# Mixture-of-experts layer of a perceiver kernel: transposed first product, weights fetched by row tile, results accumulated into the output by indirect transfers

### What does this kernel compute?

```python
def _L1_ffn_ref(x, gate_w, w1, w2):      # w1: 8 x 256 x 1024, w2: 8 x 1024 x 256
    gate_logits = jnp.einsum('bnd,de->bne', x, gate_w)
    gate_probs = jax.nn.softmax(gate_logits, axis=-1)
    top_k_probs, top_k_idx = jax.lax.top_k(gate_probs, 2)
    top_k_weights = top_k_probs / jnp.sum(top_k_probs, axis=-1, keepdims=True)
    comb = jnp.sum(jax.nn.one_hot(top_k_idx, E, dtype=x.dtype) * top_k_weights[..., None], axis=2)
    h = jax.nn.gelu(jnp.einsum('bnd,edf->benf', x, w1))
    expert_out = jnp.einsum('benf,efd->bend', h, w2)
    return jnp.einsum('bne,bend->bnd', comb, expert_out)
...
x = x + _L1_ffn_ref(_layernorm(x, axis=-1), L1_ffn_gate_w, L1_ffn_w1, L1_ffn_w2)
```

### What was edited?

The rows of the HBM buffer get two more elements, the token's weight for that expert and its number; the pad rows carry the number 2048. So the router writes two copies of the normalised tokens (the second made by ScalarE), computes the weights ahead of the row numbers, and stores x to the output before the experts begin. The router's loops and the experts' loop are unrolled. Of the experts' weights only w2 is resident; for each of now 39 row tiles SyncE reads the tile's expert and fetches its w1 (1 MB) into one of three buffers. H takes the 128x128 blocks of w1 as the stationary operand and the turned tile, 128 columns, as the moving one, so that the hidden layer comes out turned: the eight transposes and their copies are gone, and gelu writes the operand of Y. VectorE scales the result rows by their weights, and GpSimd adds them to the output with one accumulating indirect transfer for each tile, which drops rows out of bounds; each waits for the one before. The combining stage is gone.

```diff
+def pairs_in_turn(head, tail, tail_first=False):
+
+
+    for u in range(PAIRS_OF_TILES + 1):
+        if u and tail_first:
+            tail(u - 1, (u - 1) % 2)
+        if u < PAIRS_OF_TILES:
+            head(u, u % 2)
+        if u and not tail_first:
+            tail(u - 1, (u - 1) % 2)
...
-ROW_TILES = -(-((CHOSEN * TOKENS + MOE * (P - 1)) // P) // 2) * 2
+ROW_TILES = (CHOSEN * TOKENS + MOE * (P - 1)) // P
 ROWS = ROW_TILES * P
+WEIGHT_AT, TOKEN_AT, ROW = DIM, DIM + 1, DIM + 2
 
...
-        zeros = st.sb("zeros", [P, DIM])
-        xn = [st.sb(f"xn{i}", [P, PAIR, DIM]) for i in range(2)]
+        zeros = st.sb("zeros", [P, ROW])
         xnT = [st.sb(f"xnT{i}", [P, PAIR, KC, P]) for i in range(2)]
-        xn_all = st.sb("xn_all", [P, TILES, DIM])
+        copies = [st.sb(f"copy{n}", [P, TILES, ROW]) for n in range(CHOSEN)]
+        token, weight = st.sb("token", [P, TILES]), st.sb("weight", [P, CHOSEN, TILES])
+        slots = st.sb("slots", [P, CHOSEN, TILES], U32)
         probs, one, two, score, both, count, count2, place = (
             st.sb(n, [P, TILES, MOE]) for n in ("probs", "one", "two", "score", "both", "count", "count2", "place"))
...
+                sp.dma_start(token[:], a["token"]).then_inc(s_w, 16)
+                sp.wait_ge(s_zero, 2)
 
                 sp.dma_start(rows.rearrange("(t p) d -> p t d", p=P),
-                             zeros[:, :].unsqueeze(1).to_broadcast([P, ROW_TILES, DIM])).then_inc(s_zeroed, 16)
-                sp.wait_ge(s_w, 64)
+                             zeros[:, :].unsqueeze(1).to_broadcast([P, ROW_TILES, ROW])).then_inc(s_zeroed, 16)
+                sp.dma_start(out.rearrange("(t p) d -> p t d", p=P), res.x[:]).then_inc(s_begun, 16)
+                sp.wait_ge(s_w, 80)
                 sp.wait_ge(s_zeroed, 16)
+                sp.wait_ge(s_begun, 16)
 
             @block.tensor
...
+                    nc.scalar.activation(pair_of(copies[1], u)[:, :, 0:DIM], pair_of(copies[0], u)[:, :, 0:DIM],
+                                         ACT.Copy).then_inc(s_copied, 1)
...
+                pool.wait_ge(s_copied, PAIRS_OF_TILES)
 
                 for n in range(CHOSEN):
                     pool.wait_ge(s_slots, n + 1)
                     for t in range(TILES):
-                        pool.indirect_dma_start(rows, bass.IndirectOffsetOnAxis(res.slots[:, n, t:t + 1], 0),
-                                                xn_all[:, t, :],
+                        pool.indirect_dma_start(rows, bass.IndirectOffsetOnAxis(slots[:, n, t:t + 1], 0),
+                                                copies[n][:, t, :],
                                                 None).then_inc(s_scattered, 16)
                 pool.wait_ge(s_scattered, 16 * CHOSEN * TILES)
...
-                    if not isinstance(u, int) or u > 1:
-                        dve.wait_ge(s_turn, u - 1)
                     for j in range(PAIR):
-                        ins = nc.vector.tensor_scalar(xn[p][:, j, :], pair_rows(res.x, u, j),
+                        ins = nc.vector.tensor_scalar(pair_rows(copies[0], u, j)[:, 0:DIM], pair_rows(res.x, u, j),
                                                       pair_rows(res.mean_var, u, j)[:, 0:1], pair_rows(res.rstd, u, j),
                                                       ALU.subtract, ALU.mult)
                     ins.then_inc(s_xn, 1)
-                    dve.wait_ge(s_xn, u + 1)
-                    nc.vector.tensor_copy(pair_of(xn_all, u), xn[p][:, :, :])
 
...
+                for n, chosen in enumerate((one, two)):
+                    dve_step(nc.vector.tensor_tensor(score[:], probs[:], chosen[:], ALU.mult))
+                    dve_step(nc.vector.tensor_reduce(weight[:, n, :], score[:], AX.X, ALU.add))
+                dve_step(nc.vector.tensor_tensor(peak[:], weight[:, 0, :], weight[:, 1, :], ALU.add))
+                dve_step(nc.vector.reciprocal(peak[:], peak[:]))
+                for n in range(CHOSEN):
+                    dve_step(nc.vector.tensor_tensor(copies[n][:, :, WEIGHT_AT], weight[:, n, :], peak[:], ALU.mult))
+                    dve_step(nc.vector.tensor_copy(copies[n][:, :, TOKEN_AT], token[:]))
...
-                    nc.vector.tensor_copy(res.slots[:, n, :], slot[:]).then_inc(s_slots, 1)
+                    nc.vector.tensor_copy(slots[:, n, :], slot[:]).then_inc(s_slots, 1)
                     dve.wait_ge(s_slots, n + 1)
-
-                for n, chosen in enumerate((one, two)):
-                    dve_step(nc.vector.tensor_tensor(score[:], probs[:], chosen[:], ALU.mult))
-                    dve_step(nc.vector.tensor_reduce(res.weight[:, n, :], score[:], AX.X, ALU.add))
-                dve_step(nc.vector.tensor_tensor(peak[:], res.weight[:, 0, :], res.weight[:, 1, :], ALU.add))
-                dve_step(nc.vector.reciprocal(peak[:], peak[:]))
-                for n in range(CHOSEN):
-                    dve_step(nc.vector.tensor_tensor(res.weight[:, n, :], res.weight[:, n, :], peak[:], ALU.mult))
...
-MOE_ORDER = ["X1", "G0", "H1", "Y0"]
-
-
-def moe_experts(nc, res, rows, outs):
+EXPERT_WEIGHTS = 3
+
+
+def moe_experts(nc, res, a, rows, out):
+
+
 
     with ExitStack() as ctx:
         st = Stage(nc, ctx, "moe")
-        xs = [st.sb(f"xs{i}", [P, DIM]) for i in range(2)]
-        y = [st.sb(f"y{i}", [P, DIM]) for i in range(2)]
-        xsT, hidden, hiddenT = st.sb("xsT", [P, KC, P]), st.sb("hidden", [P, HIDDEN]), st.sb("hiddenT", [P, FC, P])
-        x_ps, y_ps = st.ps("x"), st.ps("y")
-        h_ps, g_ps = ([st.ps(f"{n}{i}") for i in range(2)] for n in ("h", "g"))
-        s_turn, s_xsT, s_h, s_hidden = (st.sem(n) for n in ("turn", "xsT", "h", "hidden"))
-        s_g, s_hiddenT, s_y, s_y_sb = (st.sem(n) for n in ("g", "hiddenT", "y", "y_sb"))
-        s_xs, s_stored = ([st.sem(f"{n}{i}") for i in range(2)] for n in ("xs", "stored"))
-
-        def loop(eng, step):
-            def body(j, p, last=False):
-                for what in MOE_ORDER:
-                    ahead = int(what[1])
-                    if not (ahead and last):
-                        step(j + ahead, (p + ahead) % 2, what[0])
-
-            for what in MOE_ORDER:
-                if what[1] == "1":
-                    step(0, 0, what[0])
-
-            body(0, 0)
-            body(1, 1)
-            with eng.Fori(1, ROW_TILES // 2 - 1) as i:
-                body(2 * i, 0)
-                body(2 * i + 1, 1)
-            body(ROW_TILES - 2, 0)
-            body(ROW_TILES - 1, 1, last=True)
+        xs, y, hiddenT = ([st.sb(f"{n}{i}", shape) for i in range(2)]
+                          for n, shape in (("xs", [P, ROW]), ("y", [P, DIM]), ("hiddenT", [P, FC, P])))
+        w1 = [st.sb(f"w1_{i}", [P, KC, HIDDEN]) for i in range(EXPERT_WEIGHTS)]
+        xsT = [st.sb(f"xsT{i}", [P, KC, P]) for i in range(2)]
+        weight, token = st.sb("weight", [P, ROW_TILES]), st.sb("token", [P, ROW_TILES], U32)
+        x_ps = st.ps("x")
+        h_ps, y_ps = ([st.ps(f"{n}{i}") for i in range(2)] for n in ("h", "y"))
+        s_turn, s_xsT, s_h, s_hiddenT, s_y, s_y_sb = (st.sem(n) for n in ("turn", "xsT", "h", "hiddenT", "y", "y_sb"))
+        s_xs, s_tags, s_added = [st.sem(f"xs{i}") for i in range(2)], st.sem("tags"), st.sem("added")
+        s_w1 = [st.sem(f"w1_{i}") for i in range(EXPERT_WEIGHTS)]
+
+        def owner(eng, j):
+
+            return eng.value_load(res.owner[0:1, j:j + 1], min_val=0, max_val=MOE - 1)
 
         with nc.Block() as block:
             @block.sync
             def _(sp):
                 source = rows.rearrange("(t p) d -> t p d", p=P)
-                target = outs.rearrange("(t p) d -> t p d", p=P)
-
-                def one_tile(m, j):
-                    return m[j] if isinstance(j, int) else m[bass.ds(j, 1)].rearrange("a p d -> (a p) d")
-
-                def load(j, p):
-                    sp.dma_start(xs[p][:, :], one_tile(source, j)).then_inc(s_xs[p], 16)
-
-                def store(j, p):
-                    sp.dma_start(one_tile(target, j), y[p][:, :]).then_inc(s_stored[p], 16)
-
-                for j in range(2):
-                    load(j, j)
-                with sp.Fori(0, ROW_TILES // 2 - 1) as i:
-                    for p in range(2):
-                        j = 2 * i + p
-                        ahead, now, done = sp.snap(j + 2), sp.snap(j), sp.snap(j + 1)
-                        sp.wait_ge(s_turn, done)
-                        load(ahead, p)
-                        sp.wait_ge(s_y_sb, done)
-                        store(now, p)
-                for j in (ROW_TILES - 2, ROW_TILES - 1):
-                    sp.wait_ge(s_y_sb, j + 1)
-                    store(j, j % 2)
-                for p in range(2):
-                    sp.wait_ge(s_stored[p], 16 * (ROW_TILES // 2))
+                weights = a["L1_ffn_w1"].rearrange("e (k p) f -> e p k f", p=P)
+
+                def load(j):
+                    after(sp, s_turn, j - 1)
+                    after(sp, s_tags, 2 * (j - 1))
```

(254 more changed lines are left out.)

### What did one profiled run look like?

How to read it: one execution, slowest core, us unless ns; L and a number is a source line. 1 busy time by engine, 2 the same in 40 slices (tenths; PEclk the granted TensorE clock), 3 DMA queues, 4 the chain that set the end, 5 groups by cost and what they waited for, 6 DMA issues and landing times. The chain is left out here.

```text
span 2034.5 us, 44343 instructions
## 1 busy us (share of the span) xinstructions
PE 1754.1 (86%) x16840; PEld 1236.3 (61%) x16841; DVE 1068.0 (52%) x2766; ACT 589.3 (29%) x1378; POOL 258.0 (13%) x328
## 2 busy tenths in 40 slices
PE   4999997699995499999999979999976249999990
PEld 2777765599984455555555537777755227677660
DVE  3666666466754356666666646666656302222223
ACT  2555554244431200000000025555543011111110
POOL 1101010255550000000000011101100320000005
PEclk9999999699998599999999989999987569999995
DMA  3101110500000000000000011101426110100104
GB/s 103 33 24 31 33 45 3 165 3 3 4 3 7 24 5 0 0 0 0 0 0 0 0 32 33 34 22 33 188 72 201 39 57 31 36 31 31 36 26 126
DMA packets 56368, 77.06 MB, mean 38 GB/s; under 512 B 6672, under 2 KB 40848, under 8 KB 56208
## 3 DMA queue, kind: packets, MB, share of 16 engines
q1 hardware_dynamic: 53136, 66.39, 10.4%
q0 software_dynamic: 3072, 8.39, 1.3%
HBM read 57.99 MB, written 16.78 MB: 37 GB/s over the span
## 5 line engine op out<-in xcount | busy, mean ns | idle before, releaser
L1240 PE MATMUL switch_m_ps<-switch_held_wqkv,switch_xnT 128*128 128x384 f32 x1024 | 358.7, 488 | 1.0 <-ACT switch_xnT L1280 1.0
L1240 PEld LDWEIGHTS switch_m_ps<-switch_held_wqkv,switch_xnT 128*128 128x128 f32 x1024 | 189.6, 191 | 140.0 <-issue 45.0
L1319 DVE SCALAR_TENSOR_TENSOR switch_qkv<-switch_m_ps,held_route,switch_qkv 128x384 f32<-128x384 f32 x240 | 148.2, 617 | 115.4 <-PE switch_m_ps L1240 114.8
L1786 PE MATMUL moe_h_ps<-moe_held_w,moe_xsT 128*128 x320 | 149.2, 610 | 0.8 <-ACT moe_xsT L1822 0.6
L373 PE MATMUL x_turn_ps<-res_ident,x_probs 128*128 128x128 f32 x1024 | 142.8, 275 | 4.5 <-DVE x_probsT L511 2.4
L1804 PE MATMUL moe_y_ps<-moe_held_w,moe_hiddenT 128*128 x640 | 144.8, 379 | 1.0 <-DVE moe_hiddenT L1840 1.0
L1845 DVE COPY moe_y<-moe_y_ps 128x256 f32<-128x256 f32 x40 | 17.0, 425 | 243.7 <-PE moe_y_ps L1804 243.7
L1804 PEld LDWEIGHTS moe_y_ps<-moe_held_w,moe_hiddenT 128*128 128x128 f32 x640 | 121.5, 190 | 34.4 <-issue 19.9
L1345 DVE SCALAR_TENSOR_TENSOR res_x<-switch_o_ps,held_route,res_x 128x256 f32 (+1 forms) x256 | 123.8, 484 | 34.8 <-PE switch_o_ps L1267 19.7
L373 PEld LDWEIGHTS x_turn_ps<-res_ident,x_probs 128*128 128x128 f32 x1024 | 118.0, 141 | 32.4 <-issue 19.8
L345 PE MATMUL x_stage_ps<-x_ctxT,x_weights_wk 128*128 128x512 f32 x256 | 130.8, 635 | 7.7 <-ACT x_queries L421 3.0
(11 more groups left out here) (275 smaller groups left out, 2644.7 us busy)
## 6 DMA issues: line engine op xcount, KB each, us to landing
x_ctxT<-in_ctx_T SPq DMA_DIRECT2D x32, 512.0 KB, 3.7
moe_held_w<-in_L_ffn_w SPq DMA_DIRECT2D x2, 8192.0 KB, 26.3
rows<-gate_zeros SPq DMA_DIRECT2D x1, 5120.0 KB, 16.6
moe_xs<-rows SPq DMA_DIRECT2D x40, 128.0 KB, 2.0
outs<-moe_y SPq DMA_DIRECT2D x40, 128.0 KB, 1.7
res_x<-in_x SPq DMA_DIRECT2D x2, 1024.0 KB, 6.7
switch_held_wo<-in_L_ffn_o_proj SPq DMA_DIRECT2D x1, 2048.0 KB, 17.9
out<-res_x SPq DMA_DIRECT2D x4, 512.0 KB, 3.4
```

The costliest lines, as they stand in the source:

```text
L1240: mm = nc.tensor.matmul(m_ps[e % M_BANKS][:, 0:3 * FFN_HEAD], xnT[p][:, k, :], wqkv[:, e, k, :], start=k == 0, stop=k == KC - 1)
L1319: ins = nc.vector.scalar_tensor_tensor(qkv[p][:, :], product, weight, qkv[p][:, :], ALU.mult, ALU.add)
L1786: mm = nc.tensor.matmul(h_ps[n][:, :], xsT[:, k, :], res.w1[:, bass.ds(e * KC + k, 1), n * 512:(n + 1) * 512].rearrange("p a f -> p (a f)" ...
```

### How fast was the old version?

| | |
|---|---|
| time, median of 3 (lowest, highest) | 2036.88 us (2034.97, 2037.85) |
| profiled execution: its own time, its span | 2036.28 us, 2034.5 us |
| TensorE matmul busy over the span | 1754.1 us (86%) |
| experts stage, 1665 to 1981 us: TensorE busy, granted clock, mean DMA share | 314.89 of 316 us, 1.00, 0.10 |
| from the first gather, 1987.03 us, to the end: TensorE, GpSimd, VectorE busy | 0, 30.30 and 15.53 of 47.47 us |
| router's 32 scatters: first and last begin | 1606.78 us, 1646.32 us |
| first load of a row tile issued, first transpose | 1652.69 us, 1655.53 us |

### What was predicted before the run?

TensorE was taken to bound the experts stage, GpSimd's gathers the combining stage. 2036.9 - 31 (transposes) - 8 (fortieth tile) - 46 (combining) + 3 (first w1 fetch) + 3 (router) = 1958 us, range 1945 to 1985 us.

### Did it help?

Faster: a run takes 3.7% less time than it did.

The changed kernel takes 1961.92 us, the median of four runs (1959.35 to 1964.82); the kernel before took 2035.93 us in its four. The ratio is 0.9634, 95% interval 0.962 to 0.9648: 74 us less. The profiled execution has a span of 1957.1 us, against 2034.5 us, and the other three runs spans of 1958.1 to 1962.7 us.

A forecast was written before the change was run, and what follows sets the result against it.

The forecast's parts named there:

- The transposes: Experts stage: without eight transposes (0.87 us), with H at 3.56 us, a tile falls 0.80 us; 31 us less over 39 tiles.
- The fortieth tile: Experts stage: 39 row tiles instead of 40, worth 8 us less.
- The combining stage: Kernel's end: 50.9 us after the last result copy become an estimated 5 us (issue, accumulating transfer, closing barrier); 46 us less.
- The first fetch of w1: Experts stage's start: 1 MB of w1, fetched only once its expert is known, adds some 3.3 us once.
- The router: Router: weights computed ahead of the row numbers, the wait for one more constant and longer rows add about 3 us.
- The way to slower: Experts loop: chained accumulating transfers, behind w1 in the queues, make a tile 9.9 us, the time 2063 us; slower at 0.05.

### Why was the prediction right, and the one term that was too large?

The forecast was 1958 us, by 31 us for the transposes, 8 us for one row tile fewer and 46 us for the combining stage, less 3 us each for the first fetch of w1 and for the router. Measured: 1961.92 us against 2035.93 us, 74 us less (the two profiled executions lie 77 us apart). The main causes of the gain are two: the combining stage, with TensorE idle and GpSimd issuing 32 gathers, is gone (with it put back alone the changed kernel took 2001.93 us, 40.0 us more), and the eight transposes of each row tile are gone (with the first product's old form put back alone it took 1992.68 us, 30.8 us more). That the forecast came within 4 us is in part luck: the combining stage gave 5 us less than forecast, but the router cost 2 us less, and some 4 us that the forecast had not named were won in the experts stage's first and last tiles.

- **The transposes, forecast 31 us.** Right in size. The forecast took them at 0.87 us a tile, and the price of the narrow first product at 0.07 us, read from another stage's eight f32 matmuls of 128 columns, each with its weight load, which pass in 0.89 us. Here 32 of them took 3.57 us, against 3.49 us for the eight wide ones. A tile fell from 8.03 to 7.24 us, and 39 x 0.79 is 31 us. Not all of it is the form: with the old form put back alone a tile took 7.98 us, since in the unrolled loop the wide form takes 3.43 us. So the form gives 0.74 us a tile, 29 us, and unrolling 0.05 us, 2 us. The run with the old form back lost 2 us more ahead of its first result (19.7 us from the first transposes to the first scaled result, against 17.2 us).

- **Unrolling, taken at nothing.** The loops were unrolled in the same change. The kernel before with its experts loop unrolled and 39 row tiles took 2028.87 us, 6.4 us less than its 2035.24 us, with a tile at 7.98 us in place of 8.03 us. So unrolling isn't what makes the shorter tile; it gives 2 us in all.

- **The fortieth tile, forecast 8 us.** That run's time prices it at 6.4 us together with the unrolling (5 to 9 us by the interval). In its trace the results of the stage take 10.0 us less from the first to the last, 8 us for the tile and 2 us for unrolling.

- **The combining stage, forecast 46 us, was the mis-sized term.** The 50.9 us from the last result to the end were read rightly; what takes their place was put at 5 us and is 9.7 us in the trace, so 41.2 us were won (40.0 us by the run with the stage put back). The forecast counted one issue, one landing and the closing. Two things were missing, a small one and a large one. The small one: the last add waits for the one before it, because without a first product between them the last two results are ready 3.5 us apart (1943.46 and 1946.92 us), while the add before, though it moves only 0.03 MB, takes 3.9 us from issue to issue (1944.73 to 1948.64 us). That costs 0.5 us: the last add is issued 1.24 us behind its result, the one before it 0.79 us. The large one is the closing. The last add, which has next to no row to write, lands at 1951.3 us, no packet is seen from 1951 us until the last microsecond, and the span ends at 1957.1 us. Before, where the last work was SyncE's store, its packets ran until 2033 us and the span ended 1.5 us later. The timeline doesn't tell what the 5.8 us are, and no run was made for them; that stays open.

- **The first fetch of w1, forecast 3 us.** Near in size: the first product begins 5.07 us behind the first transposes, where it began 1.24 us behind them, so 3.8 us. The forecast took 1 MB at the rate of the 8 MB load, 3.3 us; a fetch has a median landing of 4.9 us. The wait that ended last was not the fetch itself but the second tile's rows queued behind it, which TensorE turns ahead of the first product: the fetch landed at some 1662.7 us, the rows at 1663.0 us. The Trainium skill, in "DMA: Bandwidth & Descriptors", section "Anatomy of one DMA — SWDGE (gpsimd) path", fits a DMA by 2.0 us plus its bytes at 436 GB/s, for transfers that GpSimd issues; by that, an estimate of 4.4 us for 1 MB, near the 4.9 us measured on SyncE's queue. No later fetch shows in the time: with w1 fetched for the first three row tiles alone the kernel took 1962.72 us.

- **The router, forecast 3 us.** From the router's first DMA issue to the first transposes of the experts stage 98.76 us pass instead of 97.75 us, so 1 us more. The traces differ by another 1.9 us ahead of it, which is within what the runs of one kernel differ by (spans 1957.1 to 1962.7 us). The weights computed ahead of the row numbers are ten short VectorE steps, 2.66 us from 1600.13 to 1602.79 us, and partly lie where VectorE had waited 1.31 us for TensorE's counts.

- **A gain the forecast had not named.** From the first product to the last scaled result the stage shrank by 43 us, 326.85 to 283.90 us. Thirty-nine steady tiles give 31 us and the dropped one 8 us; the last 4 us lie in the first and last tiles, 3.4 us of them between the first product and the first result (15.5 us before, 12.1 us after). The clock goes with it: before, the first tile's product took 6.55 us in place of 3.5, at a mean granted clock of 0.53; after, its first half took 3.1 us at 0.63, and each later half 1.8 us at 1.00. How much of the 3.4 us is the clock's and how much the new order of the tiles was not separated.

- **The way to slower, a chain of adds of 9.9 us a tile, did not come about.** The median landing of an add is 3.8 us, so reading and writing back cost 1.0 us over the plain gather's 2.8 us and not another 2.8 us; 0.6 us of it are GpSimd's own longer work at the issue (1.56 against 0.95 us). In the loop it waits for VectorE's result, never for the add before it. But the queueing that the forecast put into it is real. With each tile added twice the kernel took 2126.76 us; the add of each pair that met a fetch of w1 took 6.8 us to landing, the other one 3.6 to 3.8 us. With the fetches left out as well, both took 3.7 us, with 4.5 us from the one issue to the next (1852.62 to 1857.14 us), and the time was 2037.6 us. So the margin is smaller than these 4.5 us against a tile's 7.24 us suggest: an estimate for an add that meets a fetch, 6.8 us and 0.7 us of issue, is 7.5 us, more than a tile. In the changed kernel the fetch is issued some 3 us before the add (1702.88 and 1705.86 us, 1796.70 and 1800.05 us), and with its 4.9 us it is mostly through when the add's packets start.

- **The wait for each add was left in place.** The Trainium skill says in "DMA: Bandwidth & Descriptors", section "Rules for kernel authors", that an accumulating DMA reads its destination and writes it later, and that an addition landing in between is lost, so each has to wait for the earlier one's semaphore. Two experts' tiles can hold the same token, so a kernel without the wait would race; it wasn't tried.

### What carries over to other kernels?

When a product's result has to be turned for the next product, look at which operand is stationary: with the weights stationary the result comes out turned, and here the narrow form cost 0.08 us more than the wide one had (0.14 us in the same unrolled loop), while 0.87 us of transposes went. A stage that only gathers and adds at the end, with the matmul engine idle, is worth its full length if the same rows can be accumulated by transfers that run beside the loop; then compare the transfer's cycle with the tile's, as it is beside the other traffic and not alone. At the end of a kernel count the whole tail: the last two transfers in turn (0.5 us here), and above all the closing (5.8 us here).

### What did the runs show of the hardware?

- f32 matmuls of 128 columns with a weight load each pass at 0.112 us (32 in 3.57 us) at full clock, nearly the rate by column of those of 512 columns (8 in 3.43 us in the unrolled loop and 3.49 us in the other, a quarter as many loads). That the loads stay hidden at this width was read from another stage and holds here.

- An accumulating indirect transfer of 128 rows of 1 KB lands 3.8 us after issue (median), a plain indirect gather of the same size after 2.8 us; GpSimd is busy for 1.56 us with the one and 0.95 us with the other. One whose rows are nearly all out of bounds and dropped still takes GpSimd 1.56 us and lands after 2.7 us.

- A small transfer beside a 1 MB fetch waits for it, though another engine issued it: 6.8 us instead of 3.7 us.

- TensorE's granted clock fell in a wait of 4.7 us. With every tile added twice it stood idle for 4.72 us before 1854.17 us, ahead of a first product, and the granted clock was 0.50 (1.2 GHz) in the stretch behind that wait; with waits of 1.5 us, where every tile was added twice and the later fetches were left out, its mean was 0.99. A window of the first of these kernels and one of the second (window, its length, PE, PEld, DVE, ACT, POOL busy with counts, PEclk, DMA share, GB/s):

```profile
1855.50:1857.00 1.50, 1.50 (x9) 1.50 (x9) 0.00 (x0) 0.00 (x0) 0.00 (x0) 0.50 0.49 63
```

```profile
1700.00:2000.00 300.00, 256.82 (x1703) 232.55 (x1703) 31.24 (x132) 40.60 (x68) 102.67 (x66) 0.99 0.28 39
```
